# A graph attention layer: the AND of a segment made in one instruction or in two halves

## The edit

ScalarE compares tiles 0, 1, 2 and 4, 5, 6 of a segment in place of 0 to 5, and counts up after each three. VectorE compares tiles 3 and 7, and makes the AND in two instructions of 1024 words, one for tiles 0 to 3 and one for tiles 4 to 7, each with its own wait for ScalarE. TensorE waits for the second half where it first needs it. The first three segments of the first head, which are compared in an earlier stage, count by two.

```diff
@@ -25,8 +25,9 @@
 BYTE = (2.0 ** 6, 2.0 ** 14, 2.0 ** 22, 2.0 ** 29)
 ROW_SCALE = (0.5, 8.0)
 
-ACT_TILES = (0, 1, 2, 3, 4, 5)
-DVE_TILES = (6, 7)
+ACT_TILES = (0, 1, 2, 4, 5, 6)
+DVE_TILES = (3, 7)
+HALF = SEG // 2
 
 
 HALVES = (slice(0, 4), slice(4, 8))
@@ -383,8 +384,8 @@
 
             def load_s1(n):
                 if n >= 2:
-                    sp.wait_ge(cmp_act, (n - 1) * NSEG)
-                    sp.wait_ge(pos_done, (n - 1) * NSEG)
+                    sp.wait_ge(cmp_act, 2 * (n - 1) * NSEG)
+                    sp.wait_ge(pos_done, 2 * (n - 1) * NSEG)
                 b, h = n // NH, n % NH
                 sp.dma_start(s1b[n % 2], s1_rows[h * NB + b].partition_broadcast(P)
                              ).then_inc(s1b_loaded[n % 2], 16)
@@ -544,7 +545,7 @@
                             act.wait_ge(h_ready, (O_CMP + (q + 1) * RB) // (K * 4) + 1)
                         i = compare(0, q, MADE_ACT[c])
                         if c == len(MADE_ACT) - 1:
-                            i.then_inc(cmp_act, 1)
+                            i.then_inc(cmp_act, 2)
 
             def low_parts(n, half):
                 if half == 0:
@@ -589,10 +590,11 @@
                         if q >= 3:
                             act.wait_ge(seg_used, q - 2)
                         for c in ACT_TILES:
-                            if s == 1 and n and c == 4:
+                            if s == 1 and n and c == 5:
                                 low_parts(n - 1, 0)
                             i = compare(n, s, c)
-                        i.then_inc(cmp_act, 1)
+                            if c in (ACT_TILES[2], ACT_TILES[5]):
+                                i.then_inc(cmp_act, 1)
                     if s == 1 and n:
                         low_parts(n - 1, 1)
                     if s == 3 and n:
@@ -756,18 +758,21 @@
 
             def take_positive(n, s):
                 b, h, q = n // NH, n % NH, n * NSEG + s
-                dve.wait_ge(cmp_act, q + 1)
                 dve.wait_ge(cmp_dve, q + 1)
                 if b == 0 and h == 0:
                     dve.wait_ge(adj_evac, 4 * s + 4)
                 elif h == 0:
                     dve.wait_ge(adjt_loaded[s], b * 16)
-                dve.tensor_tensor(cmp32[s % 3], cmp32[s % 3], adjt32[:, s * SW:(s + 1) * SW], ALU.bitwise_and
-                                  ).then_inc(pos_done, 1)
+                for k in range(2):
+                    dve.wait_ge(cmp_act, 2 * q + k + 1)
+                    words = slice(k * SW // 2, (k + 1) * SW // 2)
+                    dve.tensor_tensor(cmp32[s % 3][:, words], cmp32[s % 3][:, words],
+                                      adjt32[:, s * SW + k * SW // 2:s * SW + (k + 1) * SW // 2], ALU.bitwise_and
+                                      ).then_inc(pos_done, 1)
 
             def take_negative(n, s):
                 q = n * NSEG + s
-                dve.wait_ge(pos_done, q + 1)
+                dve.wait_ge(pos_done, 2 * q + 2)
                 if q >= 2:
                     dve.wait_ge(seg_used, q - 1)
                 dve.tensor_tensor(neg32[s % 2], cmp32[s % 3], adjt32[:, s * SW:(s + 1) * SW], ALU.bitwise_xor
@@ -1099,7 +1104,7 @@
                 hp = n % 2
                 for s in range(NSEG):
                     q = n * NSEG + s
-                    pe.wait_ge(pos_done, q + 1)
+                    pe.wait_ge(pos_done, 2 * q + 1)
                     if s % 2 == 0:
                         pe.wait_ge(v_loaded[hp][s // 2], n // 2 * 16 + 16)
                     if s == 0:
@@ -1114,6 +1119,7 @@
                                          skip_group_check=True)
 
                     if s in (0, NSEG - 1):
+                        pe.wait_ge(pos_done, 2 * q + 2)
                         pe.wait_ge(neg_done, q + 1)
                         for bank in range(6):
                             if s == 0 and bank == 3:
@@ -1131,6 +1137,8 @@
                             if sg:
                                 pe.wait_ge(neg_done, q + 1)
                             for c in range(SEG):
+                                if sg == 0 and c == HALF:
+                                    pe.wait_ge(pos_done, 2 * q + 2)
                                 for t in range(IBT):
                                     i = accumulate(c, 2 * t + sg, False)
                     i.then_inc(seg_used, 1)
```

## What the kernel has to compute

```python
h = einsum('ni,hif->hnf', x, W)
s1 = einsum('hnf,hf->hn', h, a1)
s2 = einsum('hnf,hf->hn', h, a2)
scores = leaky_relu(s1[:, :, None] + s2[:, None, :], negative_slope=0.2)
scores = where(adj[None] > 0, scores, -9e15)
att = softmax(scores, axis=-1)
out = einsum('hnm,hmf->hnf', att, h)
out = transpose(out, (1, 0, 2)).reshape(N, 512)
return layernorm(x + elu(out))
```

## The kernel as it stood

| | |
|---|---|
| time, median of 3 (range) | 2510.78 us (2509.87 to 2511.57) |
| profiled execution: its own time / span | 2509.89 us / 2508.1 us |
| TensorE matmul busy | 2423.8 us, 97% of the span |
| VectorE busy | 2292.1 us, 91% |
| ScalarE busy | 2178.6 us, 87% |
| AND, line 765 | 288 of 2286 ns; 107.4 us of idle time before them, 107.0 us of it for ScalarE's compare |
| XOR, line 773 | 288 of 2283 ns; no idle time before them |
| ScalarE's compare, line 474 | 1716 of 1137 ns |

### Its profile

One profiled execution on the slowest core, in us unless ns is written; L12 is line 12 of the kernel. 1 busy time (PEld: TensorE's weight loads), 2 busy tenths in 40 slices (PEclk: granted clock), 3 DMA queues, 4 the chain that ended last, 5 costly groups with the idle time before them and its releaser, 6 DMA issues.

```text
span 2508.1 us, 87242 instructions
## 1 busy us (share of the span) xinstructions
PE 2423.8 (97%) x39896; PEld 2278.2 (91%) x39896; DVE 2292.1 (91%) x2226; ACT 2178.6 (87%) x2624; POOL 2.3 (0%) x15
## 2 busy tenths in 40 slices
PE   7999999999999999999999999999999999999996
PEld 3444799999999999999999999999999999999996
DVE  6578899999999999999999999999999999999997
ACT  3498898999899999889999889999889999899995
POOL 0000000000000000000000000000000000000000
PEclk9999999999999999999999999999999999999998
DMA  8498945446565456574456564456564555332210
GB/s 258 152 276 262 304 168 191 170 163 232 201 226 191 146 188 229 181 251 163 146 194 241 187 228 168 164 201 230 198 222 159 173 177 196 137 133 88 95 62 36
DMA packets 261058, 463.16 MB, mean 185 GB/s; under 512 B 14664, under 2 KB 186696, under 8 KB 242248
## 3 DMA queue, kind: packets, MB, share of 16 engines
q1 hardware_dynamic: 256240, 455.98, 52.8%
q10 hardware_dynamic: 4448, 1.57, 0.3%
HBM read 387.71 MB, written 69.80 MB: 182 GB/s over the span
## 4 chain that ended last, share of the span: by engine, by line
PE 48%; DVE 13%; ACT 10%; issue 4%; DVEq 0%; ACTq 0%
PE ps L1112 47%; ACT shared L474 8%; DVE shared L773 4%; DVE shared L752 2%; DVE shared L765 2%; DVE adj_f L660 1%; DVE stats L846 1%; PE ps L1022 1%; DVE z L806 1%; DVE z L817 1%; DVE z L828 0%; ACT z L565 0%; DVE shared L838 0%; ACT z L558 0%; ACT L567 0%
## 5 line engine op out<-in xcount | busy, mean ns | idle before, releaser
L1112 PE MATMUL ps<-shared 128*128 128x130 f16 x36864 | 2135.3, 220 | 39.6 <-DVE z L806 26.7
L1112 PEld LDWEIGHTS ps<-shared 128*128 128x128 fp8e4 x36864 | 2110.6, 98 | 47.3 <-issue 47.2
L474 ACT ACTIVATE shared<-z,n 128x1024 int8<-128x1024 f32 x864 | 915.3, 1137 | 12.3 <-PE ps L1112 9.8
L474 ACT ACTIVATE shared<-s1b,n 128x1024 int8<-128x1024 f32 x852 | 902.7, 1137 | 7.9 <-PE ps L1112 7.8
L765 DVE TENSOR_TENSOR shared<-shared,adjt 128x2048 int32<-128x2048 int32 x288 | 658.3, 2286 | 107.4 <-ACT shared L474 107.0
L773 DVE TENSOR_TENSOR shared<-shared,adjt 128x2048 int32<-128x2048 int32 x288 | 657.5, 2283 | 0.0
L752 DVE TENSOR_SCALAR shared<-s1b,sc 128x1024 int8<-128x1024 f32 x300 | 211.2, 746 | 0.0
L752 DVE TENSOR_SCALAR shared<-z,sc 128x1024 int8<-128x1024 f32 x288 | 202.8, 746 | 0.0
L660 DVE TENSOR_SCALAR adj_f<-adj_in 128x2048 uint8<-128x2048 int32 x144 | 175.6, 1219 | 23.2 <-DMA adj_in<-in_adj_dram 23.1
L1085 PE MATMUL ps<-shared 128*128 128x512 f32 x384 | 169.3, 596 | 1.2 <-ACT z L521 1.2
L470 ACT CAST z<-ps 128x512 int32<-128x512 f32 x120 | 69.2, 577 | 108.5 <-PE ps L1022 108.5
(11 more groups left out here) (105 smaller groups left out, 604.2 us busy)
## 6 DMA issues: line engine op xcount, KB each, us to landing
shared<-v_scratch SPq DMA_DIRECT2D x144, 1040.0 KB, 8.6
adj_in<-in_adj_dram SPq DMA_DIRECT2D x144, 1024.0 KB, 7.0
adjt_scratch<-z SPq DMA_DIRECT2D x120, 256.0 KB, 7.0
adjt<-adjt_scratch SPq DMA_DIRECT2D x30, 1024.0 KB, 9.1
v_scratch<-z SPq DMA_DIRECT2D x12, 1040.0 KB, 6.0
z<-in_x_dram SPq DMA_DIRECT2D x48, 256.0 KB, 5.3
s1b<-negs_scratch SPq DMA_DIRECT2D x24, 512.0 KB, 6.6
z<-negs_scratch SPq DMA_DIRECT2D x24, 512.0 KB, 6.7
```

The source lines that it names most:

```text
L474: return act.activation(cmp_i8[s % 3][:, c * IB:(c + 1) * IB], s1b[n % 2], ACT.Sign, bias=n2[:, h, s * SEG + c:s * SEG + c + 1])
L1112: return pe.matmul(ps[:, r // PER_BANK, at:at + REG], m[:, c * IB + t * P:c * IB + (t + 1) * P], V[hp][:, s * SEG + c, sg], start=first, s ...
```

## On the chip

Change in run time: -1.1%.

The changed kernel takes 2483.71 us (median of 4, 2483.39 to 2485.61) against 2510.91 us: a ratio of 0.9894, 95% interval 0.9876 to 0.9911.

A forecast was written before the change was run, and what follows sets the result against it. The prediction took TensorE to set the time from the second head on. About 0.85 us saved at each of five block changes, 4.3 us in all, gave 2506.5 us, with a range of 2499 to 2513 us.

The forecast's parts named there:

- TensorE sets the time, so the change can earn only from 32 us around the block changes: From the second head on, TensorE waits for VectorE only 25.6 us at the join and 6.7 us at the XOR.
- VectorE's idle 1.87 us takes in half of the AND, which then ends 1.1 us earlier: After the XOR ending at 667.74 us: half the AND runs while VectorE idles, the other half ends about 1.1 us earlier.
- About 0.85 us for each block change: At each of five block changes, about 0.85 us is left after two or three more split ANDs, 4.3 us in all.
- The 4.1 us wait for the join shortens too: TensorE's longest wait for the join of a head's sums, 4.1 us, lies down the chain from the earlier AND.
- A split costs 0.08 us: On VectorE, each AND made in two instructions costs an estimated 0.08 us more; 288 instructions are added.
- The further waits on TensorE are free: TensorE's added waits for the AND's halves should cost nothing, since the tiles are ready long before.

## Review

### Why the prediction was wrong

The main cause: before the change the pace of a head was not TensorE's but that of a ring of VectorE and ScalarE. VectorE's division released ScalarE's ELU, the ELU held up ScalarE's compare of segment 4, and VectorE stood 1.87 us waiting for that compare. Turns of 45.2 and 45.5 us alternated, and TensorE needs 44.9 us. With half of the AND inside the wait, ordinary heads went from 45.37 to 44.91 us on average, and VectorE came to the block changes with a lead: its last XOR of a head was done 1.55 us ahead of TensorE's first matmul on it, where before TensorE had taken it as soon as it was done (0.15 us). The 25 ordinary heads, those away from a change of blocks, gave 11.7 us of the gain and the five changes of blocks 14.6 us. The kernel took 2510.9 us before and 2483.7 us after the change; with the halves kept, but the first one waiting for all six tiles, it took 2524.7 us, and with one whole AND and the ELU moved behind the compare 2487.3 us.

- **TensorE sets the time, so the change can earn only from 32 us around the block changes.** This is the step that failed. The prediction took TensorE for the pace maker because its listed waits for VectorE came to 32 us, and it left out the one row beside them, 25 waits of 0.15 us, without a reason. They came at the start of one ordinary head after another, and here a wait in each turn of the loop was the sign that something else set the loop's pace. By starts each was 0.31 us, and another 0.29 us that the profile doesn't list stood ahead of the last segment of every second head. The 25 ordinary heads, forecast at zero, gave 11.7 us.
- **VectorE's idle 1.87 us takes in half of the AND, which then ends 1.1 us earlier.** Right. The second half came 0.67 us after the first, and the XOR followed earlier.
- **About 0.85 us for each block change.** Mis-sized: a change of blocks, three heads, fell from 144.6 to 141.8 us, 2.8 us for each of four, and 3.5 us at the last. The forecast counted the shift at one wait in the block change itself, and not the lead from the heads before it. There was also a second wait, at segment 1: with halves in segment 4 alone VectorE's lead was 0.52 us and a block change took 144.2 us, with those of segment 1 too 1.51 us and 142.9 us.
- **The 4.1 us wait for the join shortens too.** At the first four block changes it did not: at the first it was 4.11 us and is 4.16 us. TensorE's segment ahead of the wait and the way to the join both start when the same XOR ends, at 685.24 us before and 681.35 us after the change: between the XOR and the join come the layer norm statistics on VectorE and ScalarE's root, four compares and copy of the low parts. So the two ends of the wait moved together. Only at the last block change did it fall, from 2.97 to 2.07 us. Before the change:

```profile
682.96 2.28 DVE L773 TENSOR_TENSOR shared<-shared,adjt 128x2048 int32<-128x2048 int32 x1
...
689.26 0.30 ACT L571 ACTIVATE std<-mvs,epsc 128x8 f32<-128x8 f32 x1 [5.17 <-DVE mvs L849]
...
694.10 0.64 ACT L558 ACTIVATE z<-ps 128x585 f32<-128x585 f32 x1
...
695.98 0.76 DVE L806 TENSOR_TENSOR z<-ps,z 128x585 f32<-128x585 f32 x1
...
697.00 9.72 PE L1112 MATMUL ps<-shared 128*128 128x130 f16 x128 [4.11 <-DVE z L806]
```

and after it:

```profile
679.07 2.28 DVE L778 TENSOR_TENSOR shared<-shared,adjt 128x2048 int32<-128x2048 int32 x1
...
685.36 0.30 ACT L572 ACTIVATE std<-mvs,epsc 128x8 f32<-128x8 f32 x1 [3.77 <-DVE mvs L854]
...
690.21 0.64 ACT L559 ACTIVATE z<-ps 128x585 f32<-128x585 f32 x1
...
692.15 0.76 DVE L811 TENSOR_TENSOR z<-ps,z 128x585 f32<-128x585 f32 x1
...
693.16 9.10 PE L1117 MATMUL ps<-shared 128*128 128x130 f16 x128 [4.16 <-issue]
```

  What went at these four was the wait of 1.40 us ahead of the last segment (by starts 1.96 us, and 0.56 us after the change, with 0.40 us of other matmuls in either) and part of the one a head later.
- **A split costs 0.08 us.** Right: two halves take 2.35 us and one AND 2.28 us. The Trainium skill's page "Vector Engine (DVE) Microarchitecture Reference" (section "Measured stream behaviour on trn2") gives about 75 ns for an instruction after overlap; the trace agrees with 0.07 us.
- **The further waits on TensorE are free.** Right: with TensorE waiting for the whole segment the kernel took 2483.6 us, with its early start 2483.7 us.

The page "Perfetto Trace Analysis" of the Trainium skill (section "Optimizing Scalar/DVE Operations") says that breaking up instructions of an engine that isn't saturated can let work complete sooner where it makes others idle. The runs agree for the two segments at which VectorE waited in most heads (2489.4 us against 2511.1 us) and show a price with the other four split alone (2517.8 us).

### What to carry to other kernels

A short wait of the busiest engine that comes back in every turn of a loop can say that a ring of the other engines is longer than its work; add up that ring from the timeline, from one engine's wait round to the same wait a turn later, and do so before pricing a change by the busiest engine's idle time. Here splitting the instruction paid 21.7 us at the two waits on the other engine. Splitting the other four segments cost 6.7 us by itself and gave 5.7 us on top of those two, when a new wait had come up. Before splitting, look at what the other engine does ahead of the awaited work: moving the ELU by one segment gave 23.8 of the 27.4 us with no instruction added.

### What the runs showed that was not expected

TensorE's idle time in the profile is too small by about 0.16 us for each wait, since a matmul is recorded with 220 ns and the next can start 57 ns after it: 0.15 us shown was 0.31 us by starts, and waits shorter than that show as no idle time at all.

A wait of about 4.1 us is followed by a stretch of lower clock: the 128 matmuls after it took 9.72 us before the change and 9.10 us after it, where others take 7.49 us, and TensorE's records show the lower level, 1.2 GHz, in part of that stretch (a mean granted clock of 0.87 from 680 to 700 us before, 0.91 after). At the last block change a wait of 2.97 us was followed by it too before the change (0.78 from 2179.7 to 2187.3 us), and the wait of 2.07 us after the change was not (1.00 from 2150 to 2165 us). Since the four long waits stayed, most of this cost stayed: by starts these stretches lost 10.8 us over all block changes before (five stretches) and 8.5 us after (four).
